# Gated cross-attention and ternary feed-forward on eight cores: the same steps in other orders on five engines, and in other banks of PSUM

### What does this kernel compute?

```
q, k, v = layernorm(x) @ Wq, ctx @ Wk, ctx @ Wv          # 16 heads of 64
attn    = softmax(q @ k.T / 8)                            # per head, 224 x 750
x       = x + tanh(g_xattn) * ((attn @ v) @ Wo + bo)
y       = layernorm(x)
h       = y @ (tern(w_fc) * scale).T + gate * (y @ v_low.T @ fast_b.T @ u.T)   # 2048 wide
x       = x + tanh(g_ffn) * (relu(h) ** 2 @ (tern(w_proj) * scale).T)
```

### Which lines change?

The table `ORDER` is replaced by another with the same steps, in other orders on all five engines, and with other bank numbers. Six lines of code in the engines' programs follow it: a wait that stood at step 0 of a kind now stands at the step of that kind that comes first in TensorE's list (`FIRST`), and `PB` of VectorE waits for all `K` of TensorE.

```diff
@@ ORDER
     "sync": """
-        ctx.0 wv.0.0 ctx.1 wv.1.0 ctx.2 wv.2.0 x.0 wk.0 wk.1 wk.2 wv.0.1 wv.1.1 wv.2.1 wq.0 wq.1 wq.2 wq.3
+        ctx.0 wv.0.0 ctx.1 wv.1.0 ctx.2 wv.2.0 x.0 wk.0 wk.1 wk.2 wv.0.1 wv.1.1 wv.2.1 wq.0 wq.1 wq.2 bo.0 wq.3
...
     "tensor": """
-        V.2.0@5 V.6.0@6 V.0.0@7 V.2.1 V.6.1 V.4.0@3 V.4.1 V.8.0@2 V.8.1 V.6.2 V.10.0@4 V.2.2 V.0.1 X.1@6 X.0@5
+        V.4.0@0 V.8.0@1 V.2.0@2 V.10.0@3 V.6.0@4 V.10.1 V.8.1 V.0.0@5 V.0.1 V.0.2 V.2.1 V.2.2 V.10.2 V.4.1 V.6.1
...
@@
+        FIRST = {}
+        for step in order["tensor"]:
+            FIRST.setdefault({"slow": "unit", "F": "unit"}.get(step[0], step[0]), step)
+            FIRST.setdefault("ends " + step[0], step)
@@
-                    dve.wait_ge(*made["tensor", "K", PAIRS - 1, 1])
+                    dve.wait_ge(*all_of("tensor", "K"))
@@
-                    if i == 0:
+                    if step == FIRST["K"]:
                         for d in range(CCH):
@@
-                        if n == 0:
+                        if step == FIRST["unit"]:
                             for group in range(G_FC):
@@
-                        if n == 0:
+                        if step == FIRST["ends F"]:
                             for half in range(2):
```

More of the change, by code:

```diff
@@ L119 @@
+        rows.4 Q.4 K.3.1 K.3.0 rows.5 K.4.0 rows.6 K.4.1 K.5.1 K.5.0 rows.7 K.6.1 K.7.0 K.6.0 K.7.1 out.0 out.1
+        out.2
     """,
     "gpsimd": """
-        norm.0 tern.0 tern.1 tern.2 residual.0 tern.3 umake.0 tern.4 mul.0 tern.5 mul.1 mul.2 tern.6 tern.7
-        mul.3 mul.4 mul.5 mul.6 low.0 low.1 low.2 low.3 low.4 low.5 low.6 low.7 low.8 low.9 low.10 low.11 low.12
-        low.13 low.14 low.15
+        norm.0 residual.0 tern.0 tern.1 tern.2 tern.3 umake.0 tern.4 mul.0 mul.1 tern.5 tern.6 mul.2 mul.3
@@ L124 @@
+        tern.7 mul.4 mul.5 mul.6 low.0 low.1 low.2 low.3 low.4 low.5 low.6 low.7 low.8 low.9 low.10 low.11
+        low.12 low.13 low.14 low.15
     """,
     "scalar": """
-        tanh.0 peak.ctx.2 V.6 peak.wk.1 V.2 X.1 X.0 X.2 V.0 peak.wq.1 cut.ctx.1 X.3 cut.wk.1 peak.wq.3 cut.ctx.0
-        cut.wk.0 cut.wk.2 cut.ctx.2 sum.0 V.4 sum.1 K.0.1 K.1.0 Q.4 Q.0 sum.2 Q.2 Q.1 K.1.1 K.0.0 Q.5 Q.3 sum.3
-        Q.6 Q.7 V.8 K.2.0 K.2.1 V.10 R.0 S.0.0 S.0.1 S.0.2 fbsq.0 R.1 N.0 S.1.0 S.1.1 sum.4 S.1.2 K.3.1 R.2 N.1
@@ L129 @@
[L129 to L133, removed]
@@ L134 @@
-        relu.1 square.1 square.2 square.3 relu.5 relu.6 relu.4 square.4 square.5 square.6 relu.9 relu.10 relu.7
-        square.7 relu.11 relu.8 square.8 square.9 relu.12 square.10 relu.13 relu.14 square.11 square.12
-        square.13 square.14 relu.15 square.15
+        tanh.0 peak.ctx.2 V.0 V.2 peak.wk.1 V.10 V.6 V.8 peak.wq.1 cut.wk.0 cut.ctx.2 X.3 cut.wk.2 cut.ctx.0
+        cut.wk.1 X.1 peak.wq.3 X.2 X.0 sum.0 cut.ctx.1 sum.1 Q.0 K.0.1 Q.5 K.0.0 Q.7 K.2.0 Q.3 sum.2 Q.2 K.2.1
+        sum.3 V.4 K.1.1 Q.1 Q.6 K.1.0 R.0 fbsq.0 Q.4 R.1 S.0.0 S.0.1 S.0.2 S.1.0 S.1.1 N.0 S.1.2 K.3.1 R.2
```

78 lines of the change are left out of this document (42 added, 36 removed).

### What did one profiled run look like?

The page is one execution under the profiler, slowest core; times in us unless marked ns, Lnnn a source line. Parts: engine busy times, 40 slices in busy tenths (PEclk is TensorE's granted clock), DMA queues, the critical chain, the costliest instruction groups (busy, mean ns, idle before and its releaser), DMA issues.

```text
span 218.3 us, 4081 instructions; the slowest of 8 cores (214.3 to 218.3 us)
## 1 busy us (share of the span) xinstructions
PE 204.1 (93%) x1436; PEld 154.0 (71%) x1436; DVE 144.7 (66%) x298; ACT 116.1 (53%) x268; POOL 52.6 (24%) x73
## 2 busy tenths in 40 slices
...
DMA packets 12323, 20.48 MB, mean 94 GB/s; under 512 B 3408, under 2 KB 6192, under 8 KB 11792
## 3 DMA queue, kind: packets, MB, share of 16 engines
...
q10 hardware_dynamic: 496, 0.04, 0.2%
...
## 4 chain that ended last, share of the span: by engine, by line
PE 75%; DVE 9%; DMA 9%; SPq 2%; issue 2%; POOL 1%; ACT 0%; DVEq 0%; ACTq 0%; POOLq 0%
PE ps L1044 16%; PE ps L985 9%; PE ps L966 8%; PE ps L1139 6%; PE ps L1073 6%; DMA xt<-in_x 6%; PE ps L923 5%; PE ps L975 5%; PE ps L1026 4%; PE ps L1000 4%; PE ps L1027 4%; DMA rows<-in_w_proj 3%; PE ps L1054 3%; SPq L487 1%; DVE row_max L794 1%
## 5 line engine op out<-in xcount | busy, mean ns | idle before, releaser
L1044 PE MATMUL ps<-e_room,vals 125*128 125x224 f32 x192 | 43.9, 359 | 0.8 <-ACT e_room L651 0.8
L794 DVE TENSOR_REDUCE row_max<-ps 112x1 bf16<-112x750 f32 x32 | 29.8, 932 | 10.7 <-PE ps L1000 10.2
L966 PE MATMUL ps<-proj_t,e_room 128*125 128x512 f32 x72 | 34.1, 618 | 2.4 <-DMA proj_t<-in_wv 2.4
L1044 PEld LDWEIGHTS ps<-e_room,vals 125*128 125x128 f32 x192 | 33.9, 190 | 2.9 <-ACT e_room L651 1.1
L651 ACT ACTIVATE e_room<-ps,score_scale 125x448 f32<-125x448 f32 x48 | 28.5, 627 | 12.2 <-issue 8.2
L433 POOL TENSOR_SCALAR rows<-rows,fc_inv 128x512 f32<-128x512 f32 (+1 forms) x20 | 19.5, 991 | 48.5 <-DVE fc_inv L807 48.5
L966 PEld LDWEIGHTS ps<-proj_t,e_room 128*125 128x125 f32 x72 | 13.7, 197 | 17.4 <-issue 16.8
L985 PE MATMUL ps<-ctx_s,wk_s 128*128 128x375 f16 x144 | 25.6, 323 | 0.0
L1026 PE MATMUL ps<-q_a,keys_a 128*125 128x224 f16 x96 | 21.1, 262 | 0.0
L1027 PE MATMUL ps<-q_b,keys_b 96*125 96x224 f16 x96 | 20.8, 259 | 0.0
L985 PEld LDWEIGHTS ps<-ctx_s,wk_s 128*128 128x128 f16 x144 | 14.0, 98 | 9.0 <-issue 1.1
(11 more groups left out here) (156 smaller groups left out, 312.4 us busy)
## 6 DMA issues: line engine op xcount, KB each, us to landing
rows<-in_w_fc SPq DMA_DIRECT2D x4, 1024.0 KB, 20.1
rows<-in_w_proj SPq DMA_DIRECT2D x4, 1024.0 KB, 5.3
stage<-in_wq SPq DMA_DIRECT2D x4, 512.0 KB, 15.2
stage<-in_wo SPq DMA_DIRECT2D x1, 2048.0 KB, 12.4
...
fc_t<-in_wk SPq DMA_DIRECT2D x3, 512.0 KB, 12.2
...
```

The costliest lines, as they stand in the source:

```text
L794: v.tensor_reduce(row_max[:, i % 2, t:t + 1], ps[0:SUB, M_BANK:M_BANK + 2, 0:KH], AX.XY, ALU.max).then_inc(done, 1)
L966: last = mm(ps[0:KT, bank_of["V", i, 0], :], ctx32[:, d * NK + c * KT:d * NK + (c + 1) * KT], wv32[:, d * INNER + half * D:d * INNER + (ha ...
L1044: last = mm(ps[:, A_BANK, 0:NQ], vals[0:KT, c * PAIRS * 3 * DH + cols.start: c * PAIRS * 3 * DH + cols.stop], e32[:, i % 2, b, k * NQ:(k + ...
```

### What were the times without the change?

| | us |
|---|---|
| median of two runs (220.88 to 221.41) | 221.15 |
| the profiled execution | 220.37 |
| its span on core 0, the slowest | 218.3 |
| spans of the eight cores | 214.3 to 218.3 |

### What did the forecast say?

TensorE was taken as the bound, only its idle time and what follows gainable. Front -2.2, `M.0.1` +0.5, other lockstep +0.5, `sum.4` -0.5, end -4.8: -6.5 us, forecast 214.6 us; forecast's range 211.6 to 217.0, overall 211.6 to 219.0.

### Faster or slower?

The edit saved 1.6% of the run time.

The changed kernel takes 218.35 us (median of 11 runs) against 220.72 us for the kernel before (10 runs). In some runs of either kernel, five of these 11 among them, two or more cores of a die were granted only 0.87 of the clock on average and the time was 235 us or more; all ratios, and the times given for the experiments, are without such runs. For the change the median is then 217.9 us and the ratio 0.984 (0.980 to 0.989), 3.4 us less at the middle of that interval. The profiled execution took 216.58 us against 220.37. So the sign held, and the time lies in the range of 211.6 to 219.0 us, but past the 217.0 us at which the forecast itself ended, in the part that was kept for the rivals. The forecast gave 0.72 to a gain of over 2%; what was measured is 1.6%, in an interval that just reaches 2%. The gain was about half of the 6.5 us that the sum had.

What follows compares the result with a forecast made beforehand.

Steps and rivals of the forecast that it cites:

- The end: From `turn.0` on: the wait at `turn.1`, the first `F` wait and the low clock behind them go, -4.8 us.
- The cover of `turn.1`: At the end: `F` matmuls ahead of `turn.1` last 0.2 us longer than VectorE's `resid.1` and `renorm.1`.
- The rival that the end is only rearranged: At the end: late VectorE work makes TensorE rest again, only 1 us gained, 218.4 us; chance 0.09.
- The middle: Stretch of `M` steps and `sum.4`: lockstep of TensorE and VectorE costs +0.5 and +0.5 us, `sum.4` gives -0.5.
- `M.0.1`: Start of the middle: VectorE comes late to `M.0.0`, behind `T.0.0` and `K.2.0`, +0.5 us.
- the rest of the lockstep: Other places between `M` steps where VectorE has more work than TensorE: +0.5 us in all, bounds 0 and 5.
- `sum.4`: Middle: ScalarE's wait there for `w_proj` rows held up an `A`; -0.5 us, bounds 0.8 gained and 2 lost.
- The front's mechanism: First `V` to `X`: more `V` steps cover the 0.62 us chunk wait and 1.58 us `X` wait, -2.2 us.
- a clock term: At the end: without the rest, TensorE's clock should not fall to 0.50 for 3 us, 1.4 us gained.
- VectorE as the bound between `M.0` and `M.10`: Rival in the middle: VectorE, 86% busy, costs 5 us instead of 0.5, giving 219.1 us; chance 0.12.
- The slower case: Rival: clock falls in dense stretches; at 0.95 throughout 10.0 us more, 224.6 us; chance 0.04.
- the first `K` waits for a late cut: Rival in front: the first `K` waits 1 to 2 us for the last cut, 216.1 us, within the forecast's range.

Runs made afterwards that it cites:

- the new end alone: Kernel before up to `P.1.4`, then the changed order of TensorE, VectorE and ScalarE: 215.1 us, 0.975 against the kernel before.
- the filled rest: Kernel before plus 52 unused matmuls on the unit matrix in TensorE's wait ahead of `turn.1`: 219.4 us, 0.994.
- the earlier `M.0.0`: Changed kernel with five VectorE steps reordered so `M.0.0` comes ahead of `K.2.0` and `rowscale.2`: 216.5 us, 0.980 against the kernel before.
- the old end: Changed order up to `P.1.4`, then the end of the kernel before: 222.2 us, 1.006 against the kernel before.
- the 90-matmul kernel: Changed kernel with 90 instead of 40 unit-matrix matmuls ahead of the first `V`: 215.5 us, 0.977 against the kernel before.
- with `wo` moved: Kernel before with the changed end, and the `wo` load put behind `rows.7`, the last load of `w_proj`: 215.9 us, 0.983.

### Why was the prediction half right?

**The end held.** Predicted -4.8 us; -5.5 on the mean core, -5.3 on the slowest, and -5.6 as a timed kernel with the new end alone. Of that 1.4 us is the clock, as the filled rest shows. The cover of `turn.1`, 0.2 us in the sum, was used up: it starts 0.07 us behind `renorm.1`. The rival that the end is only rearranged fell.

**The middle is the step that missed most.** I wrote +0.5 us for `M.0.1`, +0.5 for the rest of the lockstep and -0.5 for `sum.4`, +0.5 together; it was +2.3. Three things are in it. The waits at `M.0.0` and `M.0.1` are 0.46 and 0.41 us, 0.9 where I had 0.5 for one of them, and the earlier `M.0.0` shows that they move rather than go. `sum.4` gained nothing: I knew that its load would be issued later behind `wo`, and still took the middle of the bounds on the side of a gain. On five cores `M.0.0` to `M.15.1` is 95.6 us, on the other three up to 1.3 us more, which is 0.4 us on the mean core; before, the mean core was 0.1 over its least of 91.9 us, as only core 0 had the wait that I took 0.5 us off for. What is left, some 1.1 us on every core, stands in no row of idle time. The groups of matmuls are other ones now, and a few of the same count are busier (on core 0 between the two marks, the 128 of `T` 9.4 us against 8.8, the 64 of `Q` 13.5 against 13.1). One could guess that more changes between kinds of matmul cost this, but TensorE goes from one line to another 335 times between the two marks now (counted on core 4), against 328 times before (core 1). The cause stays open.

**The front's mechanism was right, its size was not.** Both waits went, as written. But the 2.2 us were read off core 0. Before, TensorE rested 2.2 to 2.7 us in this stretch on cores 0, 2 and 4 only, and 0.2 us at most on the other five; the mean core gained 1.7. And I carried the first matmuls over as "six in 4.37 us", without asking why they took 0.73 us each. They are slow because the clock falls with the rest before them, as at `turn.1`: the records of cores 1, 2 and 5 show it, and 90 matmuls in that rest remove it. The sum had a clock term only for the end. It costs five of the eight cores 1.4 to 3.0 us on the way to `G.ctx_wk` (19.8 us without it), 1.4 us on the mean core. The old order hid that, since `X` waited for its input in any case: more matmuls at the start give 1.001 there and even out the cores in the new order. The first load, too, lands when it lands; I held its start fixed at 8.61 us, and in the profiled execution the slowest core's came 1.2 us later. Over many runs this last part is not a loss, as the mean and the slowest core fell alike.

**With the old end, front and middle together** cost +1.3 us as a timed kernel, where the sum had -1.7. These 3.0 us are nearly the whole difference between the forecast and the result (6.5 less 3.4); the ledger has +0.9 for the same stages on the mean core and +1.7 on the slowest.

**The other rivals.** VectorE as the bound between `M.0` and `M.10` fell, with its 5 us. The page's row for `M` on VectorE has it waiting for TensorE, 9.2 us in all, and not the reverse:

```profile
L800 DVE TENSOR_REDUCE row_max<-ps 112x1 bf16<-112x750 f32 x32 | 29.9, 935 | 9.5 <-PE ps L1006 9.2
```

The slower case, a clock that falls in the dense stretches, did not come in the runs compared: the cores' mean clocks are 0.98 to 1.00. The Trainium skill's page "TensorE: Matmul & The Clock Gate" (section "Part 1: The HAM clock gate") has dense matmuls on three cores of a die bring the whole die to 13/16. Here eight dense cores ran at 0.98 to 1.00 in those runs, so the trace disagrees. That the first `K` waits for a late cut did not happen either: TensorE shows no wait there.

**Open.** Why the load of `w_proj` behind `wo` holds `sum.4` for up to 2.9 us on some cores and not at all on others, and why `sum.7` waits up to 1.6 us on some cores of the 90-matmul kernel too, where `wo` was issued 40 us earlier; the 1.1 us in the middle; and which version is best: the old front and middle with the new end have the lowest ratio (0.975), but 0.983 with `wo` moved, and 90 matmuls on the changed kernel (0.977) are no worse within the intervals.
